# Feeding three of the 23 expert slots of a mixture-of-experts block by matmuls with one-hot matrices

## The diff under test

The logits are computed as features (8 experts by 512 tokens in two matmul groups), biased by VectorE and turned to token rows by eight small transposes. The count of hits in earlier tiles is summed by three VectorE additions, so that the ranks need two matmuls rather than nine. For experts 0, 1 and 2, VectorE writes a one-hot matrix (token of a tile by row of the slot, 8 tiles by 128 rows) and TensorE multiplies the normalised tokens by it, which gives the transposed slot directly; these slots are no longer read back from HBM, though their rows are still scattered. The one-hot matrices lie in the fifth weight room, whose load waits until the three slots are turned, and four weight loads rather than three stand before the scatter. At the end of the block the normalisation of the first four tiles is placed behind tile 6 rather than tile 5; the argument `early` of the other callers keeps its meaning.

```diff
-L1F_HEAD = 3
+L1F_HEAD = 4
+L1F_DIRECT = 3
...
+    first = m.w[L1F_HEAD]
+    m.rows = [first[:, s * TILES * P:(s + 1) * TILES * P].rearrange("p (t n) -> p t n", t=TILES) for s in range(L1F_DIRECT)]
+    m.logit_rows = first[:L1F_E, L1F_DIRECT * TILES * P:(L1F_DIRECT + 1) * TILES * P]
...
-    for i, (a, b) in enumerate(((0, L1F_E), (L1F_E, L1F_SLOTS))):
+    for i, (a, b) in enumerate(((L1F_DIRECT, L1F_E), (L1F_E, L1F_SLOTS))):
         sp.e.dma_start(m.slots[:, a:b], rows[:, a:b]).then_inc(*sp.did(f"slots_loaded{i}", 16))
+    sp.wait_ge(at("slots_turned", L1F_DIRECT - 1))
     for s in range(L1F_HEAD, L1F_ROOMS):
         load(s, c.dram["s_Wgu"][s])
...
+    for h in range(2):
+        pe.wait_ge(at("features", 2 * h + 1))
+        mm(pe, B[4 + 2 * h][:L1F_E], [(c.wc("ws", DC)[:, k, :], c.XT[:, k, h * HALF:(h + 1) * HALF]) for k in range(DC)]
+           ).then_inc(*pe.did("projected"))
     for t in range(TILES):
-        pe.wait_ge(at("features", 3))
-        done = mm(pe, B[4][:, t * L1F_E:(t + 1) * L1F_E],
-                  [(c.XT[:, k, t * P:(t + 1) * P], c.wc("ws", DC)[:, k, :]) for k in range(DC)]
-                  + [(c.const("ones")[0:1, :P], c.w("bs"))])
+        pe.wait_ge(at("logits_biased", t // 4))
+        done = pe.e.transpose(B[5][:, t * L1F_E:(t + 1) * L1F_E], m.logit_rows[:, t * P:(t + 1) * P],
+                              c.const("eye")[:L1F_E, :L1F_E])
...
     pe.e.matmul(ranks, lhsT=c.w("earlier"), rhs=m.hits_flat, start=True, stop=False)
-    for t in range(TILES):
-        done = pe.e.matmul(ranks[:, (t + 1) * L1F_E:].rearrange("p (t e) -> p t e", e=L1F_E), lhsT=c.const("ones")[:, :P],
-                           rhs=rows_of(m.hits[:, t], TILES - t), start=False, stop=t + 1 == TILES)
-    done.then_inc(*pe.did("ranks"))
+    pe.wait_ge(at("hits", 1))
+    pe.e.matmul(ranks, lhsT=c.const("ones")[:, :P], rhs=m.before, start=False, stop=True).then_inc(*pe.did("ranks"))
 
     def turn(s):
+        if s < L1F_DIRECT:
+            pe.wait_ge(at("slot_rows", s), at("slot_features", s - 1))
+            for k in range(DC):
+                done = mm(pe, B[7][:, k * P:(k + 1) * P], [(c.XN[:, t, k * P:(k + 1) * P], m.rows[s][:, t]) for t in range(TILES)])
+            done.then_inc(*pe.did("slots_turned"))
+            return
...
+    for h in range(2):
+        v.wait_ge(at("projected", h))
+        v.e.tensor_scalar(m.logit_rows[:, h * HALF:(h + 1) * HALF], B[4 + 2 * h][:L1F_E], c.w("bs"), None, ALU.add
+                          ).then_inc(*v.did("logits_biased"))
...
+    for i, (shifted, hits) in enumerate(m.hits_by):
+        to = m.hits_by[i + 1][1] if i < 2 else m.before[:, L1F_E:]
+        step(tt, to, hits, shifted, ALU.add, signal="hits" if i == 2 else "dve_step")
...
+    step(stt, out=m.row, in0=m.rank[:, :TILES], scalar=1.0, in1=m.hits, op0=ALU.add, op1=ALU.mult)
+
+    def slot_rows(s):
+
+        step(tt, m.rows[s], rows_of(c.w("rows"), TILES), each(m.row[:, :, s], P), ALU.is_equal, signal="slot_rows")
+
+    for s in range(2):
+        slot_rows(s)
...
     step(v.e.tensor_copy, m.expert, m.expert_f, signal="slot_experts")
+    for s in range(2, L1F_DIRECT):
+        slot_rows(s)
...
-        leave_tile_dve(c, t, [at("scattered", 2 * TILES - 1, 16)])
+        leave_tile_dve(c, t, [at("scattered", 2 * TILES - 1, 16)], early=6)
```

More of the change, by code:

```diff
@@ L166, in host_layout @@
     expert = np.arange(8)
-    p[b] = {"ws": chunks(L(b, "Ws")), "bs": row(L(b, "bs")),
+    p[b] = {"ws": chunks(L(b, "Ws")), "bs": L(b, "bs")[:, None],
             "earlier": (tok[:, None] < tok[None, :]).astype(np.float32),
             "steps": wide(P * np.arange(1, 8)), "lower": wide((expert[None, :] < expert[:, None]).astype(np.float32)),
-            "jump0": wide(P * (7 - expert)), "slot_first": wide(P * expert), "slot_ids": wide(np.arange(15))}
+            "jump0": wide(P * (7 - expert)), "slot_first": wide(P * expert), "slot_ids": wide(np.arange(15)),
+            "rows": wide(np.arange(1, P + 1))}
     s["Wgu"] = np.stack([np.concatenate([chunks(L(b, "Wg")[e]), chunks(L(b, "Wu")[e]),
@@ L248 @@
     ("mask_ready", "masked", "experts_added"),
-    ("gain_ready", "queries_low", "row_maxima"),
+    ("gain_ready", "queries_low", "row_maxima", "slot_rows"),
     ("keys_low", "line_maximum", "query_squares"),
-    ("totals", "maximum_everywhere", "queries_spread_dve"),
+    ("totals", "maximum_everywhere", "queries_spread_dve", "logits_biased"),
     ("values_low", "last_variance", "own_weights"),
@@ L622, in group_normal_dve, with leave_tile_dve @@
                           ).then_inc(*v.did("normal"))
-def leave_tile_dve(c, t, free=(), early=True):
+def leave_tile_dve(c, t, free=(), early=5):
     v = c.dve
@@ L632, in leave_tile_dve @@
     statistics_dve(c, tile_of(c.X), t)
-    if t == TILES - 1 or early and t == 5:
+    if t == TILES - 1 or early and t == early:
         v.wait_ge(*free)
-    if early and t == 5:
+    if early and t == early:
         group_normal_dve(c, tile_of(c.X), first, GROUPS[0])
@@ L1218, in l0_xattn_dve @@
         if i >= 3 and (i - 3) % BT == BT - 1:
-            leave_tile_dve(c, (i - 3) // BT, early=False)
+            leave_tile_dve(c, (i - 3) // BT, early=0)
 def l0_xattn_pool(c, m):
@@ L2581, in l1_attn_dve @@
         for t in (2 * n, 2 * n + 1):
-            leave_tile_dve(c, t, early=False)
+            leave_tile_dve(c, t, early=0)
 def l1_attn_pool(c, m):
@@ L2641, in l1_ffn_memory @@
     m.hot = m.hot_flat.rearrange("p (i t e) -> p i t e", i=2, t=TILES)
-    m.hits_flat = c.spare((TILES + 1) * L1F_E)
-    m.hits = m.hits_flat.rearrange("p (t e) -> p t e", t=TILES + 1)
+    E, all_hits = L1F_E, TILES * L1F_E
+    m.cleared = c.spare(9 * E + 10 * E + 12 * E + 9 * E)
+    behind = lambda a, n: (m.cleared[:, a:a + all_hits], m.cleared[:, a + n * E:a + n * E + all_hits])
+    m.hits_by = [behind(0, 1), behind(9 * E, 2), behind(19 * E, 4)]
+    m.hits_flat, m.before = m.cleared[:, E:10 * E], m.cleared[:, 31 * E:40 * E]
+    m.hits = m.hits_by[0][1].rearrange("p (t e) -> p t e", t=TILES)
+    m.row = c.spare(all_hits).rearrange("p (t e) -> p t e", t=TILES)
     m.rank_flat = c.spare((TILES + 1) * L1F_E)
@@ L2697, in l1_ffn_pe @@
     turn_pe(c, c.XN, lambda t: c.normals[t])
+    for h in range(2):
+        pe.wait_ge(at("features", 2 * h + 1))
+        mm(pe, B[4 + 2 * h][:L1F_E], [(c.wc("ws", DC)[:, k, :], c.XT[:, k, h * HALF:(h + 1) * HALF]) for k in range(DC)]
+           ).then_inc(*pe.did("projected"))
     for t in range(TILES):
-        pe.wait_ge(at("features", 3))
-        done = mm(pe, B[4][:, t * L1F_E:(t + 1) * L1F_E],
-                  [(c.XT[:, k, t * P:(t + 1) * P], c.wc("ws", DC)[:, k, :]) for k in range(DC)]
-                  + [(c.const("ones")[0:1, :P], c.w("bs"))])
+        pe.wait_ge(at("logits_biased", t // 4))
+        done = pe.e.transpose(B[5][:, t * L1F_E:(t + 1) * L1F_E], m.logit_rows[:, t * P:(t + 1) * P],
+                              c.const("eye")[:L1F_E, :L1F_E])
     done.then_inc(*pe.did("logits"))
-    ranks = B[5][:, :(TILES + 1) * L1F_E]
+    ranks = B[4][:, :(TILES + 1) * L1F_E]
     pe.wait_ge(at("hits", 0))
     pe.e.matmul(ranks, lhsT=c.w("earlier"), rhs=m.hits_flat, start=True, stop=False)
-    for t in range(TILES):
-        done = pe.e.matmul(ranks[:, (t + 1) * L1F_E:].rearrange("p (t e) -> p t e", e=L1F_E), lhsT=c.const("ones")[:, :P],
-                           rhs=rows_of(m.hits[:, t], TILES - t), start=False, stop=t + 1 == TILES)
-    done.then_inc(*pe.did("ranks"))
+    pe.wait_ge(at("hits", 1))
+    pe.e.matmul(ranks, lhsT=c.const("ones")[:, :P], rhs=m.before, start=False, stop=True).then_inc(*pe.did("ranks"))
     def turn(s):
+        if s < L1F_DIRECT:
[4 more added lines that the diff above has]
+            return
         pe.wait_ge(at("slots_loaded0" if s < L1F_E else "slots_loaded1", 0, 16), at("slot_features", s - 1))
@@ L2786, in l1_ffn_route @@
     tt, ts, stt = v.e.tensor_tensor, v.e.tensor_scalar, v.e.scalar_tensor_tensor
-    v.e.memset(m.hits[:, TILES], 0.0).then_inc(*v.did("dve_step"))
+    v.e.memset(m.cleared, 0.0).then_inc(*v.did("dve_step"))
+    for h in range(2):
+        v.wait_ge(at("projected", h))
+        v.e.tensor_scalar(m.logit_rows[:, h * HALF:(h + 1) * HALF], B[4 + 2 * h][:L1F_E], c.w("bs"), None, ALU.add
+                          ).then_inc(*v.did("logits_biased"))
     v.wait_ge(at("logits", 0))
-    step(v.e.tensor_copy, m.logit, B[4][:, :TILES * L1F_E].rearrange("p (t e) -> p t e", t=TILES), signal="logits_copied")
+    step(v.e.tensor_copy, m.logit, B[5][:, :TILES * L1F_E].rearrange("p (t e) -> p t e", t=TILES), signal="logits_copied")
     v.wait_ge(v.last())
@@ L2802, in l1_ffn_route @@
            ).then_inc(*v.did("dve_step"))
-    step(tt, m.hits[:, :TILES], m.hot[:, 0], m.hot[:, 1], ALU.add, signal="hits")
+    step(tt, m.hits, m.hot[:, 0], m.hot[:, 1], ALU.add, signal="hits")
+    for i, (shifted, hits) in enumerate(m.hits_by):
+        to = m.hits_by[i + 1][1] if i < 2 else m.before[:, L1F_E:]
```

(7 more changed lines are left out.)

## The computation

```python
def _L1_ffn_ref(x, Ws, bs, Wg, Wu, Wd):      # x: layernorm of the residual
    D, F, E, K = (256, 688, 8, 2)
    xt = x.reshape(-1, d)
    logits = xt @ Ws + bs
    topk_w, topk_idx = jax.lax.top_k(logits, K)
    topk_w = jax.nn.softmax(topk_w, axis=-1)
    combine = jnp.sum(jax.nn.one_hot(topk_idx, E, dtype=xt.dtype) * topk_w[..., None], axis=1)
    g = jnp.einsum('td,edf->tef', xt, Wg)
    u = jnp.einsum('td,edf->tef', xt, Wu)
    h = jax.nn.silu(g) * u
    y = jnp.einsum('tef,efd->ted', h, Wd)
    return jnp.einsum('ted,te->td', y, combine).reshape(b, n, d)
```

## Where the time went without the edit

| | before |
|---|---|
| median of three runs | 3122.63 us |
| the profiled execution's own time | 3124.58 us |
| its span in the trace | 3123.3 us |
| TensorE busy | 2588.6 us (83%) |
| VectorE busy | 1775.8 us (57%) |
| GpSimd busy | 516.3 us (17%) |
| share of the chain that ended last: PE / DVE / ACT / issue / POOL / DMA | 67 / 18 / 7 / 5 / 2 / 1% |
| span's mean granted clock of TensorE, of full speed | 0.877 |

### Profiler output for the unedited kernel

The page is one execution under the profiler, slowest core; times in us unless marked ns, Lnnn a source line. Parts: engine busy times, 40 slices in busy tenths (PEclk is TensorE's granted clock), DMA queues, the critical chain, the costliest instruction groups (busy, mean ns, idle before and its releaser), DMA issues.

```text
span 3123.3 us, 45859 instructions
## 1 busy us (share of the span) xinstructions
PE 2588.6 (83%) x18381; PEld 1885.0 (60%) x18381; DVE 1775.8 (57%) x4202; ACT 1043.0 (33%) x2389; POOL 516.3 (17%) x532
## 2 busy tenths in 40 slices
PE   6899898899999788886459959999965898987783
PEld 3666556544488687563348857888733777744542
DVE  5555433476401686648611136766567777769656
ACT  2333310132210233223311115555441566524344
POOL 3222200000121100002020023223201333311000
PEclk8999898899999777987669979999976999988686
DMA  3100000222210231000086721111002112100000
GB/s 120 27 24 25 28 6 1 93 68 71 73 59 21 90 108 62 1 2 1 22 310 250 259 81 54 47 47 54 29 0 103 54 62 62 47 31 3 3 0 14
DMA packets 46964, 188.15 MB, mean 60 GB/s; under 512 B 6400, under 2 KB 20512, under 8 KB 42144
## 3 DMA queue, kind: packets, MB, share of 16 engines
q1 hardware_dynamic: 45216, 181.03, 17.0%
q0 software_dynamic: 1536, 4.20, 0.4%
HBM read 174.94 MB, written 9.18 MB: 59 GB/s over the span
## 4 chain that ended last, share of the span: by engine, by line
PE 67%; DVE 18%; ACT 7%; issue 5%; POOL 2%; DMA 1%; DVEq 0%; SPq 0%; POOLq 0%; ACTq 0%
PE bank L521 54%; PE bank L2962 2%; PE bank L531 1%; ACT weights L2991 1%; PE bank L661 1%; PE bank L979 1%; PE bank L2043 1%; PE bank L1297 1%; PE bank L4019 1%; DVE stats L598 1%; ACT L_xattn_scratch L1028 1%; DVE L_xattn_parts L3348 1%; PE bank L3281 1%; DVE L_xattn_scratch L1986 1%; DVE L_attn_scratch L2521 1%
## 5 line engine op out<-in xcount | busy, mean ns | idle before, releaser
L521 PE MATMUL bank<-L_xattn_parts 128*128 128x258 f32 (+1 forms) x2304 | 415.7, 335 | 29.0 <-DVE L_xattn_parts L3348 12.8
L521 PEld LDWEIGHTS bank<-L_xattn_parts 128*128 128x128 f32 x2304 | 344.8, 194 | 84.1 <-issue 43.5
L3089 POOL TENSOR_SCALAR weights<-weights,L_xattn_scratch 128x257 f32<-128x257 f32 x256 | 234.5, 935 | 485.6 <-DVE L_xattn_scratch L3032 485.6
L521 PE MATMUL bank<-L_ffn_scratch,weights 128*128 128x512 f32 (+2 forms) x548 | 233.3, 585 | 0.0
L521 PE MATMUL bank<-L_ffn_scratch 128*128 128x128 f32 (+4 forms) x1396 | 211.2, 305 | 11.3 <-DVE L_ffn_scratch L3612 10.7
L521 PEld LDWEIGHTS bank<-L_ffn_scratch 128*128 128x128 f32 (+3 forms) x1396 | 176.8, 184 | 39.2 <-issue 17.3
L2991 ACT ACTIVATE weights<-bank,L_xattn_scratch 128x257 f32<-128x257 f32 x256 | 118.5, 474 | 202.6 <-DVE L_xattn_scratch L3027 202.5
L521 PE MATMUL bank<-weights,L_xattn_scratch 128*128 128x512 f32 (+2 forms) x420 | 173.2, 559 | 13.9 <-DVE L_xattn_scratch L1180 10.7
L521 PEld LDWEIGHTS bank<-L_ffn_scratch,weights 128*128 128x128 f32 (+1 forms) x548 | 103.9, 199 | 128.9 <-issue 128.6
L521 PE MATMUL bank<-L_xattn_scratch 128*128 128x64 f32 (+3 forms) x928 | 160.6, 329 | 24.9 <-ACT L_xattn_scratch L1034 16.6
L521 PE MATMUL bank<-L_ffn_more_parts,L_ffn_parts 128*128 128x512 f32 x768 | 176.5, 392 | 0.0
(11 more groups left out here) (505 smaller groups left out, 4844.1 us busy)
## 6 DMA issues: line engine op xcount, KB each, us to landing
L_ffn_scratch<-in_s_Wgu SPq DMA_DIRECT2D x23, 2144.0 KB, 8.8
L_xattn_scratch<-in_ctx SPq DMA_DIRECT2D x54, 579.0 KB, 3.8
weights<-in_s_eW SPq DMA_DIRECT2D x32, 512.0 KB, 3.8
L_xattn_scratch<-in_ctx_twice SPq DMA_DIRECT2D x22, 579.0 KB, 3.7
XN<-in_s_eW SPq DMA_DIRECT2D x32, 256.0 KB, 2.8
L_xattn_scratch<-in_ctx SPq DMA_DIRECT2D x32, 193.0 KB, 2.4
weights<-in_ctx_twice SPq DMA_DIRECT2D x10, 579.0 KB, 3.7
weights<-in_ctx SPq DMA_DIRECT2D x10, 579.0 KB, 3.8
```

Source lines behind the costliest of these rows:

```text
L521: done = pe.e.matmul(out, lhsT=l, rhs=r, start=first and i == 0, stop=stop and i == n - 1)
L3089: g.e.tensor_scalar(p, p, total, None, ALU.mult).then_inc(*g.did("weights_divided"))
```

## Expected

TensorE was taken to bound the block, first in logits and ranks, then from slot 0's products on. Starting slots earlier (20 to 25 us) and the later normalisation (1.39 and about half a us) made about 24 us: 3099 us, between 3092 and 3108.

## On the chip

New time over old: 0.992, so faster.

The changed kernel takes 3096.43 us (median of four runs, 3096.30 to 3099.12) against 3123.53 us before (four runs, 3120.43 to 3124.76): 27.1 us less. The ratio on record, which is not quite that of the medians (0.991), is 0.992 with an interval of 0.9906 to 0.9934. The profiled execution took 3099.12 us, its span is 3097.8 us.

The account below looks back on a forecast made before the run.

Parts of the forecast that it names:

- what starts them earlier moves the end by as much: Slots on TensorE: once started it never waits, each slot costing 8.78 us and a 0.4 us transpose.
- the rival: Later slots: TensorE loses clock, 21 slots at 0.162 us a record cost 20 us; late weights the rest; 3130 us, chance 0.02.
- Logits: Before the scatter: eight records of 512 columns and eight small transposes, 6 to 7 us in place of 11.87.
- ranks: Before the scatter: seven of nine matmuls go, about 2.5 us, against 0.7 us of additions.
- the two one-hot matrices written ahead of the scatter: Ahead of the places: 1.22 us each, the first ready near 1576 us.
- the scatter: Writing slot rows to HBM: starts some 5 us earlier.
- Feeding a slot: TensorE, from a one-hot matrix: 32 records at 0.146 to 0.25 us, 5 to 8 us.
- slot 3: First slot still read back: comes at about 1607 us, about 5 us earlier than slot 0 had, with little waiting.
- the work on the first three slots: TensorE during the table's round trip: done by 1606 to 1612 us, where the chain before reached 1631.83; gains 20 to 25 us.
- Placing the normalisation of the first four tiles behind tile 6: End of the block: takes its 1.39 us and about half a us of waiting off the chain.

Follow-up runs that it names:

- run 13: Not a label but part of "run 13 times": the unchanged kernel before, 13 runs on the same chip, median 3119.61 us, range 3104.32 to 3126.14 us.

## Review

### Why the prediction was right

The main cause: for 31 us TensorE had stood idle while rows were scattered to HBM and read back, and the change gives it three slots' work for that time. With all slots read back, and the rest of the change kept, the block took 293.7 us instead of 277.7, so this part alone is worth 16.0 of the 20.9 us that the block (298.6 us before) lost. With a fourth slot fed the same way it took 272.0 us.

- The forecast that TensorE, not the weights, bounds the slots, and that what starts them earlier moves the end by as much, held. From the second slot behind the wait the products took 8.78 us, as before, to the end of the block, and the lead over the kernel before, 19.2 us at slot 4, was still 19.2 us behind the last slot. So the rival did not come about, in which a TensorE without its pause loses clock and the later slots run at 0.162 us a record: from 1620 to 1785 us the granted clock was 1.00 and a record took 0.146 us.
- The sizes of the parts in front were close. Logits, priced at 6 to 7 us in place of 11.87 with no row named for it, took 5.9 us from the first matmul to VectorE's copy; ranks were forecast to give 1.8 us and gave 2.5 (from the end of VectorE's count of each tile's hits to the copied ranks 4.3 us before, 1.8 after); the two one-hot matrices written ahead of the scatter, forecast at 1.22 us each, took 1.24; the scatter, forecast some 5 us earlier, began 6.3 us earlier in the block. Feeding a slot, 5 to 8 us by the forecast, took 5.5 us for the first and 3.8 for the others.
- One step failed: slot 3, the first that is still read back, was to come about 5 us earlier than slot 0 had come before, which, in the forecast's words, "costs little waiting". It came 3.1 us earlier, TensorE waited 6.4 us for it, and the products behind that wait took 11.2 us instead of 8.78. Part of this was mere speed: TensorE was through with the work on the first three slots 46.7 us into the block, by the forecast 49 to 55. The other part was the landing of the last scattered tile, 5.6 us against 2.4 before, because the fourth weight load that the change puts ahead of the scatter was still running. With three loads ahead the landing was 2.4 us again, the wait 3.4 us and the block 274.4 us. The forecast left the effect of that load on the scatter out of the sum.
- The shorter routing (logits and ranks) therefore gave less than it took off the way to the scatter: with the logits and ranks of before put back, the scatter began 9.1 us later, and the block grew by 3.7 us only.
- Placing the normalisation of the first four tiles behind tile 6 was priced at 1.9 us, and the stretch from the first gather of the outputs to the end of the block did go from 25.6 us to 23.7. But the way there was not the forecast one, the normalisation's own 1.39 us off the chain and half a us of waiting: its row of 1.40 us is still on the chain. The gain came from the wait for GpSimd ahead of it, 2.85 us before and none after. Tile 6 is added to the residual 3.35 us sooner after the first gather, and the normalisation, now behind it, takes 1.46 us of that back. That the price was met is luck. No run tried this part alone.

In sum, inside the block: 18.8 us of work moved into the pause (in the kernel before, from the transpose of slot 0 to that of slot 3), 3.1 us of earlier table, 1.9 us at the end, less 2.7 us for slow work right after the wait and 0.2 us of small differences: 20.9 us, against the forecast 24.

The other 6.2 us of the measured 27.1 are not shown to belong to the change. The two profiled executions differ by 4.6 us outside the block, in code that the change does not touch; the remaining 1.6 us are the step from these two executions to the medians. Span without the block: 2824.7 us before, 2820.1 after, and 2816.9, 2818.3, 2806.6 and 2813.4 us in the four kernels tried (all slots read back; the old logits and ranks put back; three loads ahead of the scatter; four slots fed by one-hot matrices), whose code outside the block is the same. No part of the change is seen to go with this spread of 18 us; the kernel before alone, run 13 times, ranged over 22 us. Against the median of those 13 runs, 3119.61 us, the gain is 23.2 us. So the closeness of the number is in part luck: with the block's 20.9 us alone the kernel would have come to 3102.6 us, inside the range of 3092 to 3108 but 3.6 us above the forecast of 3099.

### What to carry to other kernels

Where an engine waits out a round trip through HBM, look for part of the work behind it that can be had by another way, even a costlier one: a slot by one-hot matmuls costs TensorE 3.8 us against 0.4 us for a transpose, and it pays as long as it fits in the wait. Add up the transfers too: an early load is not free if it shares the DMA engines with the write that everything waits for. After such a change look again at what ends the wait, since the next limit (here the zero fill, then the first weights) is close behind, and judge a change of one block by that block's length where the rest of the program varies by as much as the gain.

### What the runs showed of the hardware that was not expected

- Indirect writes slow down beside a bulk load on another queue. The last tile's landing was 5.62 us and 5.80 us with the fourth load of 2144 KB in flight (the changed kernel and the one with all slots read back), and 2.40 and 2.41 us when that load had ended (the old logits and ranks put back) or had not been issued (three loads ahead of the scatter). The Trainium skill's page "DMA: Bandwidth & Descriptors", section "Queues, rings and completion order", says that each DMA engine takes packets from its queues in turn; the traces agree, with a write that is slowed and not shut out.
- A wait, even a short one, costs TensorE something beyond the wait. Behind 6.4, 3.4 and 2.5 us of waiting for the table (the changed kernel, three loads ahead of the scatter, the old logits and ranks put back), the same 60 records took 11.2, 10.9 and 10.4 us instead of 8.78, and the granted clock of those stretches was 0.76, 0.77 and 0.84; with no wait (four slots fed by one-hot matrices) it was 1.00 from the products of slot 0 on. In the pause of 31 us before, it was 0.50, the lower of the two levels.
- The same untouched code took 2806.6 to 2824.7 us in six profiles, one of each kernel. In one block of it the kernel before and the changed one differed by 3.3 us (344.8 and 341.5), and in a stretch of 60 us there the granted clock was 0.78 before and 0.87 after.
